# Two masked attention layers on 8 cores: guard sums in two pieces, score rows of the later groups through DRAM, and the node loads moved in the queue

**Profile.** The page is one execution under the profiler, slowest core; times in us unless marked ns, Lnnn a source line. Parts: engine busy times, 40 slices in busy tenths (PEclk is TensorE's granted clock), DMA queues, the critical chain, the costliest instruction groups (busy, mean ns, idle before and its releaser), DMA issues.

```text
span 357.3 us, 5581 instructions; the slowest of 8 cores (352.8 to 357.3 us)
## 1 busy us (share of the span) xinstructions
PE 308.4 (86%) x1938; PEld 90.1 (25%) x1938; DVE 281.7 (79%) x541; ACT 210.2 (59%) x369; POOL 173.5 (49%) x250
## 2 busy tenths in 40 slices
PE   3251489599999999999999999999999998998990
PEld 2010122033232322222232222222222322422340
DVE  2781299078778789979988997998899899789815
ACT  0020166258767667767677686766767865676730
POOL 8860000011065546877576677746585685744001
PEclk9995569699999999999999999999999999999997
DMA  7999999999997998499599949940000000000000
GB/s 156 181 179 173 202 174 177 170 171 176 171 172 129 150 168 147 71 146 172 100 146 162 171 76 160 159 89 3 0 0 3 0 2 1 2 0 0 3 0 15
DMA packets 5995, 37.28 MB, mean 104 GB/s; under 512 B 720, under 2 KB 1104, under 8 KB 1744
## 3 DMA queue, kind: packets, MB, share of 16 engines
q0 software_dynamic: 4608, 33.56, 57.2%
q1 hardware_dynamic: 1360, 3.38, 3.6%
HBM read 70.35 MB, written 0.13 MB: 197 GB/s over the span
## 4 chain that ended last, share of the span: by engine, by line
PE 50%; DVE 21%; DMA 12%; issue 11%; POOL 2%; ACT 2%; another core or an unknown queue 1%; POOLq 0%; DVEq 0%; ACTq 0%
PE acc L1248 24%; DVE score L863 14%; PE sums L1261 11%; DMA edges<-in_adj_dram 8%; PE score L1230 7%; DMA x<-in_nodes_dram 4%; PE sums L1203 3%; PE acc L1221 2%; PE acc L1203 1%; ACT probs L557 1%; PE acc L1282 1%; DVE u_wide L840 1%; DVE heights L825 1%; PE acc L1312 1%
## 5 line engine op out<-in xcount | busy, mean ns | idle before, releaser
L863 DVE SCALAR_TENSOR_TENSOR score<-s_row,nd_col,edges 128x512 f32<-128x512 f32 x288 | 222.4, 817 | 33.3 <-ACT probs L557 30.3
L557 ACT ACTIVATE probs<-score,d_col 128x512 f32<-128x512 f32 x288 | 180.8, 689 | 84.6 <-PE score L1230 84.5
L1248 PE MATMUL acc<-probs,values 128*64 128x512 f32 x576 | 141.7, 611 | 0.0
L1261 PE MATMUL sums<-probs,den_ones 128*9 128x512 f32 x576 | 71.0, 606 | 0.0
L1230 PE MATMUL score<-u_rows,ones_b 32*128 32x512 bf16 x288 | 51.9, 393 | 7.4 <-DVE score L863 6.0
L1248 PEld LDWEIGHTS acc<-probs,values 128*64 128x64 f32 x576 | 35.3, 137 | 59.1 <-issue 46.9
L359 POOL DMA_DIRECT2D edges<-in_adj_dram x32 | 17.9, 569 | 56.2 <-DVE score L863 55.4
L1230 PEld LDWEIGHTS score<-u_rows,ones_b 32*128 32x128 bf16 x288 | 12.9, 91 | 86.2 <-DVE score L863 53.9
L1203 PE MATMUL sums<-edges,guard_weights 128*8 128x512 bf16 x192 | 13.2, 413 | 12.1 <-DMA edges<-in_adj_dram 11.5
L411 POOL TENSOR_TENSOR tmp_a<-value_sum,dens 128x256 f32<-128x256 f32 x7 | 6.9, 981 | 29.7 <-DVE dens L891 16.1
L1261 PEld LDWEIGHTS sums<-probs,den_ones 128*9 128x9 f32 x576 | 12.0, 91 | 30.0 <-issue 29.9
(11 more groups left out here) (204 smaller groups left out, 288.4 us busy)
## 6 DMA issues: line engine op xcount, KB each, us to landing
edges<-in_adj_dram POOLq DMA_DIRECT2D x32, 1024.0 KB, 26.0
values<-in_entities_dram SPq DMA_DIRECT2D x1, 1024.0 KB, 7.7
nodes_T_sb<-in_nodes_T_dram SPq DMA_DIRECT2D x8, 128.0 KB, 9.7
x<-in_nodes_dram SPq DMA_DIRECT2D x1, 896.0 KB, 14.8
x<-in_nodes_dram SPq DMA_DIRECT2D x1, 128.0 KB, 18.8
out_dram<-values SPq DMA_DIRECT2D x1, 128.0 KB, 1.8
w_sb<-n_weights_of_layers_dram SPq DMA_DIRECT2D x1, 98.0 KB, 2.0
```

Of the source, the lines that this page charges most:

```text
L557: nc.scalar.activation(probs[:, k % PROBS, :], score[k % BANKS][:, :], ACT.Exp, bias=d_col[:, layer_of(n), jt:jt + 1], scale=BIG).then_inc ...
L863: dve.scalar_tensor_tensor(out=score[k % BANKS][:, :], in0=s_row[:, n % 2, :], scalar=nd8_col[:, layer_of(n), jt:jt + 1], in1=edges[:, edg ...
L1248: ins = pe.matmul(acc[m % 2][h:h + HALF, :], values[layer_of(n)][:, jt, :], probs[:, k % PROBS, :], start=k < first_step(m) + 2, stop=k >= ...
L1261: last = pe.matmul(sums[q * QUAD:q * QUAD + WINDOWS + 1, :], den_ones[:, :], probs[:, (b * QUADS + q) % PROBS, :], start=b * QUADS == firs ...
```

**Starting point.**

- time, median of 3 runs: 357.64 us (356.17 to 358.4)
- the profiled execution's own time: 359.4 us
- its span on the slowest core (6): 357.3 us (all cores 352.8 to 357.3)
- TensorE, VectorE, ScalarE, GpSimd busy: 86%, 79%, 59%, 49%
- chain that ended last: TensorE 50%, VectorE 21%, DMA 12%, issue 11%
- of it, `edges` DMA and `x` DMA: 8% and 4%

**Computes.**

```python
def _L0_gnn_ref(item_embs, entity_embs, adj, W, a):      # 4096 x 64, 4096 x 64, 4096 x 4096
    Wh, We = item_embs @ W, entity_embs @ W
    scores = (Wh @ a1)[:, None] + (We @ a2)[None, :]
    e = jnp.where(scores > 0, scores, 0.2 * scores)
    e = jnp.where(adj > 0, e, NEG_BIG)
    attention = jax.nn.softmax(e, axis=1)
    return jax.nn.elu(attention @ entity_embs + item_embs)

def _L1_gnn_ref(h, adj, W, a):
    Wh = h @ W.T
    e = jax.nn.leaky_relu((Wh @ a1)[:, None] + (Wh @ a2)[None, :], negative_slope=0.2)
    attention = jax.nn.softmax(jnp.where(adj > 0, e, NEG_INF), axis=1)
    return jax.nn.elu(attention @ Wh)

x = _layernorm(x + _L0_gnn_ref(x, L0_gnn_entity_embs, adj, L0_gnn_W, L0_gnn_a))
x = _layernorm(x + _L1_gnn_ref(x, adj, L1_gnn_W, L1_gnn_a))
```

**Modification.** Three things change. (1) In groups 2 to 6, `guard_sums(n + 1)` is issued in two halves of 16 tiles, the second behind the next four uses. (2) The rows `s_row` of groups 3 to 7 no longer come from TensorE and ScalarE: VectorE makes a column tile `far_col` of the query scores, TensorE turns it once, ScalarE copies it, SyncE writes it to DRAM and loads each row from there to all partitions. Five `spread_s`, five `keep_s` and five loads of `nodes_T` fall away. (3) `x` is loaded in three pieces and not two: tiles 4 to 11 behind the last chunk of group 0, and tiles 12 to 31 behind the last chunk of group 1. VectorE's work on `x` moves with it, from steps 5 to 21 of group 0 to steps 9 to 15 of group 0 and 10 to 22 of group 1.

```diff
-    OTHERS_AT = (5, 7, 9, 11, 13, 15, 17, 19, 21)
+    OTHERS_AT = (9, 12, 15, T + 10, T + 12, T + 13, T + 14, T + 16, T + 17, T + 18, T + 20, T + 21, T + 22)
+    NEAR = 3
+    TURN_ROWS_AT, KEEP_ROWS_AT = 0, 2
...
+        far_col = sb("far_col", [P, T - NEAR * GT], F32)
+        far_rows = sb("far_rows", [T - NEAR * GT, P], F32)
+        far_dram = nc.dram_tensor("far_rows_dram", (G - NEAR, B), F32, kind="Internal").ap()
...
             sp.dma_start(x[:, 0:GT, :], nodes[:, 0:GT, :]).then_inc(first_nodes_in, 16)
+
+            sp.wait_ge(chunk_in[0][CHUNKS - 1], 16)
+            sp.dma_start(x[:, GT:NEAR * GT, :], nodes[:, GT:NEAR * GT, :]).then_inc(nodes_in, 16)
             load_nodes_T(1)
-
-            sp.wait_ge(chunk_in[0][CHUNKS - 2], 16)
-            sp.dma_start(x[:, GT:T, :], nodes[:, GT:T, :]).then_inc(nodes_in, 16)
-            for g in range(2, G):
-                sp.wait_ge(rows_spread, s_use(g - 2) + 1)
-                load_nodes_T(g)
+            sp.wait_ge(rows_spread, s_use(0) + 1)
+            sp.wait_ge(chunk_in[1][CHUNKS - 1], 16)
+            load_nodes_T(2)
+            sp.dma_start(x[:, NEAR * GT:T, :], nodes[:, NEAR * GT:T, :]).then_inc(rest_nodes_in, 16)
+            sp.wait_ge(far_rows_kept, 1)
+            sp.dma_start(far_dram.rearrange("g (t p) -> (g t) p", p=P), far_rows[:, :]
+                         ).then_inc(far_rows_out, 16)
+            sp.wait_ge(far_rows_out, 16)
+            for n in range(NEAR, G):
+
+                sp.wait_ge(scored, first_step(n - 1))
+                sp.dma_start(s_row[:, n % 2, :], far_dram[n - NEAR:n - NEAR + 1, :].to_broadcast([P, B])
+                             ).then_inc(s_row_in[n % 2], 16)
...
-                if n < G and jt == due(KEEP_S_AT, n):
+                if (n < NEAR - 1 or n == G - 1) and jt == due(KEEP_S_AT, n):
                     keep_s(n + 1)
+                if n == NEAR - 1 and jt == KEEP_ROWS_AT:
+                    keep_far_rows()
...
                 for first in range(GT, T, room):
+                    if first == NEAR * GT:
+                        dve.wait_ge(rest_nodes_in, 16)
...
-                offsets(0, slice(GT, T))
+                    offsets(0, tiles)
+                    yield
+                dve.tensor_scalar(far_col[:, :], s_col[:, NEAR * GT:T], (1 - SLOPE) * UNIT,
+                                  shift[:, 0:1], ALU.mult, ALU.add).then_inc(far_cols_made, 1)
...
-                    dve.wait_ge(rows_kept, s_use(n) + 1)
+                    if NEAR <= n < G:
+                        dve.wait_ge(s_row_in[n % 2], 16 * far_loads(n))
+                    else:
+                        dve.wait_ge(rows_kept, s_use(n) + 1)
...
-                for jt in tiles:
+                here = tiles if half is None else tiles[0:T // 2] if half == 0 else tiles[T // 2:]
+                for jt in here:
...
-                last.then_inc(guard_done, 1)
+                if here[-1] == tiles[-1]:
+                    last.then_inc(guard_done, 1)
...
+            def turn_far_rows():
+
+                pe.wait_ge(far_cols_made, 1)
+                pe.wait_ge(rows_kept, u_use(NEAR - 1) + 1)
+                pe.transpose(row_bank(NEAR - 1)[0:far_col.shape[1], 0:P], far_col[:, :], ident[:, :]
+                             ).then_inc(far_rows_turned, 1)
...
                     if n not in LATE:
-                        guard_sums(n + 1)
+                        guard_sums(n + 1, half=0)
...
-                if n < G - 1 and jt == due(S_AT, n):
+                if n < NEAR - 1 and jt == due(S_AT, n):
                     spread_s(n + 1)
+                if n == NEAR - 1 and jt == TURN_ROWS_AT:
+                    turn_far_rows()
...
                 use_quad(k)
+                if n > 0 and n not in LATE and jt == 0:
+                    guard_sums(n + 1, half=1)
```

More of the change, by code:

```diff
@@ L157, in two_attention_layers @@
         chunk_in = [[sem(f"chunk_in{s}_{c}") for c in range(CHUNKS)] for s in range(SLOTS)]
+        rest_nodes_in = sem("rest_nodes_in")
+        far_cols_made = sem("far_cols_made")
+        far_rows_turned = sem("far_rows_turned")
+        far_rows_kept = sem("far_rows_kept")
+        far_rows_out = sem("far_rows_out")
+        s_row_in = [sem(f"s_row_in{i}") for i in range(2)]
         nodes_T_in = [sem(f"nodes_T_in{i}") for i in range(2)]
@@ L250, in s_use, with far_loads @@
         def s_use(n):
-            return 2 * n
+            return 2 * n if n < NEAR else G + NEAR
         def u_use(m):
-            return 2 * m + 1 if m < LAST else 2 * G + 2
+            return 2 * m + 1 if m < NEAR else m + NEAR if m < G else m + NEAR + 1
+        def far_loads(n):
+            return (n - NEAR) // 2 + 1
         def u_cells():
@@ L575, in keep_s, with keep_far_rows @@
                                          bias=shift[:, 0:1]).then_inc(rows_kept, 1)
+            def keep_far_rows():
+                act.wait_ge(far_rows_turned, 1)
+                nc.scalar.copy(far_rows[:, :], row_bank(NEAR - 1)[0:far_rows.shape[0], 0:P]
+                               ).then_inc(far_rows_kept, 1)
             def keep_u(m):
@@ L723, in other_queries @@
                 for first in range(GT, T, room):
+                    if first == NEAR * GT:
+                        dve.wait_ge(rest_nodes_in, 16)
                     tiles = slice(first, min(first + room, T))
-                    at = step(dve.tensor_tensor(few_products[:, 0:tiles.stop - first, :], x[:, tiles, :],
+                    here = few_products[:, room:room + tiles.stop - first, :]
+                    at = step(dve.tensor_tensor(here, x[:, tiles, :],
                                                 over(w_all[:, 0, QUERIES, :], tiles.stop - first),
@@ L729, in other_queries @@
                     dve.wait_ge(dve_step, at)
-                    at = step(dve.tensor_reduce(s_col[:, tiles],
-                                                few_products[:, 0:tiles.stop - first, :],
-                                                AX.X, ALU.add))
+                    at = step(dve.tensor_reduce(s_col[:, tiles], here, AX.X, ALU.add))
                     yield
                     dve.wait_ge(dve_step, at)
-                offsets(0, slice(GT, T))
+                    offsets(0, tiles)
+                    yield
+                dve.tensor_scalar(far_col[:, :], s_col[:, NEAR * GT:T], (1 - SLOPE) * UNIT,
+                                  shift[:, 0:1], ALU.mult, ALU.add).then_inc(far_cols_made, 1)
                 yield
@@ L1180, in _, with guard_sums @@
         def _(pe):
-            def guard_sums(m):
+            def guard_sums(m, half=None):
                 n, part = min(m, G), part_of(m)
@@ L1243, in use @@
                     pe.wait_ge(sum_kept, 1)
+                if k == first_step(NEAR - 1):
+                    pe.wait_ge(far_rows_kept, 1)
                 if n == G and jt == (G - 1) * GT:
```

**Predicted.** It took the DMA queue to bound group 0, and a chain through TensorE, then gapless VectorE, the steady groups. 357.6 - 2.8 - 1.0 (clock) - 0.7 + 0.5 = 353.6 us; forecast 353.5 us, range 348.5 to 357.3.

**Outcome.** Faster: a run takes 0.8% less time than it did.

The changed kernel takes 354.4 us (median of 5 runs, 354.06 to 354.52) and the kernel before 356.54 us (median of 5 runs beside it, 356.17 to 358.4). The ratio is 0.992, with a 95% interval of 0.9897 to 0.9944, so it is about 0.8% faster. The profiled executions differ by more, spans of 357.3 and 352.3 us, because the one of before was a long one (359.4 us, against the median of 356.54).

What follows compares the result with a forecast made beforehand.

Steps and rivals of the forecast that it cites:

- The outcome that the forecast held likeliest: Whole kernel: faster by over 1%, chance 0.55, against 0.37 for within 1% and 0.08 for slower by over 1%.
- The chunk's landing: Group 0, the chunk TensorE awaits for group 1's guard sums: lands about 2.8 us sooner with 640 KB behind it.
- the 4.5 us: Group 0: four chunks took 29.4 us, not 24.9; the excess went mostly to 896 KB of x and 128 KB of nodes_T.
- The clock behind the wait: Group 0, 16 count products behind the wait: 3.53 us against 1.84 us elsewhere; a shorter wait saves 1.0 us.
- VectorE's extra work in group 1: Group 1, steps 10 to 22: about 5 us more VectorE work, charged 0.5 us.
- The feared 3 to 4 us: Group 1: VectorE's extra work exceeds the lead of five banks, costs 3 to 4 us, eats the gain: 358 us.
- Little from the steady groups: Steady groups of 31.4 us: split guard sums cost the same; spread_s and keep_s lie off the chain; little gain.
- Group 2: The only group with spread_s on the chain: 0.7 us less there, with the turning counted.

**Why the prediction was right, and where its steps missed.**

The forecast was 353.5 us, with the gain from the start and little from the groups behind it. The kernel took 354.4 us, 0.992 of before, and the gain does come from the start. But the forecast was a gain of about 4 us from 357.64 us, and the measured gain is 2.1 us from 356.54 us (by the interval 2.0 to 3.7 us). That the two times lie within 0.9 us is in part luck, as the kernel before came out 1.1 us lower beside the change. The outcome that the forecast held likeliest, faster by over 1%, didn't come.

**The main cause is the 640 KB of `x` that no longer run beside group 1's adjacency chunks.** TensorE waits in group 0 for the last of these chunks; it now gets on at 61.29 us (median of the cores) and not 64.71 us. With only that load put back beside the chunks the kernel took 359.04 us (1.0045 of before), and TensorE went on at 64.57 us. With the other parts of the change and the loads in their old place it took 357.4 us, 0.9996 of before: those parts bring nothing by themselves. The Trainium skill, "DMA: Bandwidth & Descriptors", section "Issuing engines are not separate DMA queues", says that transfers issued by different engines run on the same 16 DMA engines and interleave; the trace agrees, since a load on SyncE's queue moved the landing of chunks on GpSimd's by 3.3 us (64.57 less 61.29).

- **The chunk's landing, forecast 2.8 us sooner: right in size, but 1 us of it has another source.** It was 3.4 us. The step shared out the 4.5 us by which four chunks were late over the loads beside them, by bytes. From the start on group 0's last chunk to the start on group 1's last, TensorE now needs 25.92 us and not 28.29 us (35.37 to 61.29, and 36.42 to 64.71): 2.4 us for the 2.8 us. The other 1.05 us is there at group 0's last chunk already, and it stays when the 640 KB are put back (35.50 us). The 128 KB of `nodes_T` for group 1, which the change also puts behind group 0's last chunk, may be its source; no run moved them alone.
- **The clock behind the wait, forecast 1.0 us: right in kind, but not for the core that counts.** Before, 16 count products behind the wait took 2.77 to 3.60 us on all 8 cores. After, they took 1.90 or 1.91 us on six and 3.33 and 3.41 us on cores 5 and 7. The windows of core 7 (stretch, its length, then busy time of TensorE, its weight loads, VectorE, ScalarE and GpSimd, then granted clock, DMA share, GB/s) show it at the lower level, 0.5 of 2.4 GHz, and that of core 0 behind them at the higher:

```profile
62.60:64.30 1.70, 1.70 (x15) 0.48 (x16) 0.76 (x1) 1.55 (x3) 0.00 (x0) 0.59 0.89 154
64.30:66.00 1.70, 1.70 (x13) 0.01 (x1) 0.00 (x1) 0.79 (x2) 0.00 (x0) 0.50 1.14 186
...
64.30:66.00 1.70, 1.70 (x14) 0.83 (x12) 0.79 (x4) 1.29 (x3) 0.00 (x0) 1.00 1.06 180
```

  The Trainium skill, "TensorE: Matmul & The Clock Gate", section "Part 1: The HAM clock gate", lists two states of TensorE's clock, 1.2 GHz when idle and 2.4 GHz when busy; the rows show both levels, but not why core 7 fell and core 0 didn't. The median core gained 1.3 us by it (4.7 us sooner at step 4 of group 1, less the 3.4 us). The slowest core sets the time, and in the profiled run that was core 7 (352.3 us), one of the two that kept the slow stretch. Its fall cost the time 0.6 us at most, since core 0, which didn't fall, needed 351.7 us.
- **VectorE's extra work in group 1, forecast to cost 0.5 us: right.** It cost 0.69 us: group 1 took 32.55 us, and 31.85 us with the products on tiles 12 to 31 left out (353.09 us in all). The feared 3 to 4 us didn't come. Two cores paid 0.4 and 0.9 us more by waiting for the 640 KB itself, which the forecast didn't have; core 0 is one of them.
- **Little from the steady groups: right.** Groups 3 to 5 became 0.10 us shorter each, group 6 0.17 us longer. VectorE runs a stretch of each group by itself, and the TensorE and ScalarE work that the DRAM rows take away lies inside it. Both differences are the pieces', and the rows give nothing there: with the guard sums whole and the rows through DRAM groups 3 and 4 took 31.42 us (31.43 before) and group 6 32.05 us (32.03), and with the pieces and the rows by TensorE 31.32 us and 32.19 us.
- **Group 2, forecast 0.7 us shorter: wrong.** It became 0.3 us longer. The step counted the missing score-row product and took the split for free. With whole sums and no wait, group 2 took 31.24 us, so the missing product saves 0.3 us and not 0.7; the pieces then cost 0.62 us, 31.86 us on every core. With the pieces the chain stays on TensorE until 12.2 us after the turning of group 1's results (core 1), and with whole sums until 7.75 us. Why the pieces cost that much in this group and save 0.10 us in the next was not settled.
- **What the forecast missed altogether is that the earlier start meets the chunks again in group 2.** With the moved loads alone the kernel took 356.65 us, 0.9964 of before: TensorE then reached the sums of group 3 before that group's last chunk and waited on all 8 cores, 2.35 us on the slowest, where the lower clock followed, and group 2 took 32.26 to 35.88 us. The second piece comes about 3 us later, and in the changed kernel's profile no core waits (31.86 or 31.87 us on all 8). How much the pieces add to the time isn't shown: with the sums whole and all else changed the ratio was 0.990, within the interval of the change, though five of 8 cores waited and took more than the 31.24 us of the others in group 2, one of them 35.6 us.

The steps' misses nearly cancel for the median core of the profiles: 3.4 and 1.3 us gained at the start, 0.7 and 0.3 us given back in groups 1 and 2, and 0.1 us gained behind them make 3.8 us, close to the forecast 4 us. Why the time gained only 2.1 us is known in part: cores 7 and 0 lagged as said, and the profiled execution of the kernel before was 2.9 us above its median, so that its cores may flatter the difference.

**What to carry to other kernels.**

While DMA is the limit, put loads that are needed late behind the chunk that an engine is waiting for: here 640 KB in another place of the order was worth over 3 us of landing time. Then look for the next place where the faster start meets the same stream of loads; here it was two groups on, and with the work there cut into pieces no core of the changed kernel's profile waited. Work taken off an engine in a stretch where another runs without a gap brings nothing, as the score-row products and copies of groups 3 to 6 did; the one of group 2 was worth 0.3 us.

**What was not expected of the hardware.**

How long TensorE had idled did not decide alone whether it came back at the lower clock. After waits of 1.88 and 2.48 us (cores 5 and 7 after) the 16 products took 3.33 and 3.41 us, after one of 1.89 us (core 0) 1.90 us, and before the change after one of 1.79 us (core 0) 3.31 us. With the loads in their old place and the rest of the change, five cores fell and ended with spans of 354.2 to 354.7 us, and the three that didn't with 352.2 to 352.8 us: the slowest core was one that fell.

The granted clock of a window says nothing ahead of a core's first clock entry. On core 0 after, the trace holds none before 49.97 us, and the window from 45 to 48 us reads 1.00, while 8 products took 3.68 us from 45.88 us on, against 1.94 us from 50.03 us on. The mean clocks of the cores are raised by the same gap, 0.993 on core 0 against 0.957 on core 4, whose entries begin at 22.64 us. The durations of equal products are the better witness there.
